# Attention scores as strips of 32 queries of four heads: one fp32 product each instead of split products per head

**Trace summary.** How to read it: one execution, slowest core, us unless ns; L and a number is a source line. 1 busy time by engine, 2 the same in 40 slices (tenths; PEclk the granted TensorE clock), 3 DMA queues, 4 the chain that set the end, 5 groups by cost and what they waited for, 6 DMA issues and landing times.

```text
span 691.0 us, 11001 instructions
## 1 busy us (share of the span) xinstructions
PE 679.1 (98%) x3488; PEld 572.5 (83%) x3488; DVE 474.1 (69%) x1132; ACT 440.1 (64%) x1217; POOL 464.2 (67%) x453
## 2 busy tenths in 40 slices
PE   7999999899999999999999999999999999999998
PEld 6888888688888888888888888888888888888875
DVE  5687677677676767676767676767676767688752
ACT  3565578777676666676766666767686767664310
POOL 6576568395858676776767676768686858487510
PEclk9999999999999999999999999999999999999999
DMA  8488854412131312131212130313132330100012
GB/s 287 146 288 308 273 178 161 182 31 95 43 89 42 95 32 96 31 95 32 96 32 95 32 97 31 96 32 97 37 106 88 89 120 1 31 1 1 1 46 77
DMA packets 44025, 64.11 MB, mean 93 GB/s; under 512 B 3648, under 2 KB 24384, under 8 KB 43968
## 3 DMA queue, kind: packets, MB, share of 16 engines
q1 hardware_dynamic: 43968, 63.41, 27.9%
HBM read 43.47 MB, written 19.92 MB: 92 GB/s over the span
## 4 chain that ended last, share of the span: by engine, by line
PE 90%; DVE 3%; ACT 3%; issue 1%; POOL 1%; DMA 1%; SPq 0%; ACTq 0%; DVEq 0%; POOLq 0%
PE ob L427 9%; PE ob L428 9%; PE ob L429 9%; PE pj L429 8%; PE pj L427 8%; PE pj L428 8%; PE pv L427 5%; PE pv L429 4%; PE pv L428 4%; PE tl L517 4%; PE sc L428 3%; PE sc L427 3%; PE sc L429 3%; PE sc L502 2%; PE tu L427 1%
## 5 line engine op out<-in xcount | busy, mean ns | idle before, releaser
L735 ACT ACTIVATE probs<-probs,row_min 128x128 f32<-128x128 f32 x256 | 101.0, 395 | 81.4 <-DVE row_min L1097 81.4
L1055 DVE TENSOR_TENSOR pj<-pj,cos_sb 128x512 f32<-128x512 f32 x64 | 44.8, 700 | 124.5 <-ACT rope_sin L665 124.5
L886 POOL TENSOR_TENSOR rope_sin<-rope_sin,sin_sb 128x512 f32<-128x512 f32 x64 | 83.1, 1298 | 58.4 <-ACT rope_sin L665 58.2
L665 ACT ACTIVATE rope_sin<-pj 64x512 f32<-64x512 f32 x128 | 75.9, 593 | 68.7 <-PE pj L429 67.8
L901 POOL TENSOR_TENSOR pT<-pT,band_sb 128x512 fp32r<-128x512 f32 x48 | 62.6, 1304 | 80.5 <-ACT pT L665 73.3
L427 PE MATMUL pj<-xT_hi,wq_hi 128*128 128x512 f32 x256 | 103.9, 406 | 0.0
L429 PE MATMUL pj<-xT_hi,wq_lo 128*128 128x512 f32 x256 | 100.3, 392 | 0.0
L428 PE MATMUL pj<-xT_lo,wq_hi 128*128 128x512 f32 x256 | 99.9, 390 | 0.0
L427 PE MATMUL ob<-wo_hi,oT 128*128 128x512 f32 x192 | 75.9, 395 | 0.0
L428 PE MATMUL ob<-wo_lo,oT 128*128 128x512 f32 x192 | 75.4, 393 | 0.0
L429 PE MATMUL ob<-wo_hi,oT 128*128 128x512 f32 x192 | 74.7, 389 | 0.0
(11 more groups left out here) (244 smaller groups left out, 1903.2 us busy)
## 6 DMA issues: line engine op xcount, KB each, us to landing
keys<-oT SPq DMA_DIRECT2D x16, 512.0 KB, 2.7
raw<-in_wq SPq DMA_DIRECT2D x32, 256.0 KB, 2.7
k_sb<-keys SPq DMA_DIRECT2D x16, 512.0 KB, 3.5
v_sb<-values SPq DMA_DIRECT2D x32, 256.0 KB, 4.1
raw<-in_wo SPq DMA_DIRECT2D x32, 256.0 KB, 2.6
values<-pT SPq DMA_DIRECT2D x10, 512.0 KB, 4.4
values<-stage SPq DMA_DIRECT2D x6, 512.0 KB, 4.9
resid<-in_x SPq DMA_DIRECT2D x8, 256.0 KB, 4.8
```

What stands on the lines that cost most here:

```text
L665: return nc.scalar.activation(dst, src, ACT.Copy)
L735: last = nc.scalar.activation(e, e, ACT.Exp, bias=row_min[:, s % SMALL, i:i + 1], scale=-1.0, accum_out=row_sum[:, s % SMALL, i:i + 1])
L886: nc.gpsimd.tensor_tensor(rope_sin[:, :], rope_sin[:, :], sin_sb[:, :], ALU.mult).then_inc(q_scaled, 1)
L1055: TT(pj_bank[s % 2][:, :], pj_bank[s % 2][:, :], cos_sb[:, :], ALU.mult).then_inc(q_turned, 1)
```

**Old kernel.**

| what | value |
|---|---|
| median of the runs | 693.57 us |
| profiled execution: its time, its span | 692.88 us, 691.0 us |
| granted TensorE clock, mean | 0.997 |
| busy share: TensorE, VectorE, ScalarE, GpSimd | 98%, 69%, 64%, 67% |
| TensorE busy from 140 to 540 us | 100.0 us of each 100 us |
| TensorE busy from 0 to 20 us | 15.5 us of 20 us |
| products of the scores, type fp32r | 192 x 3, issued 0.12 us apart |
| exponentials of ScalarE, 128x128 | 256, mean 395 ns, with 256 accumulator reads of 187 ns |
| minima of VectorE over two tiles, 128x256 | 64, mean 420 ns |
| predicated copies of VectorE, 128x128 and 128x256 | 64 of 298 ns, 64 of 438 ns |
| ScalarE's swap of a head's halves, 64x512 | 128 of 593 ns |

**Computes.**

```python
x = x + attention(layernorm(x), wq, wk, wv, wo)
x = x + ffn(layernorm(x), ...)      # base product, gate, thresholded mixture of low-rank experts

# attention
q, k, v = rope(x @ wq), rope(x @ wk), x @ wv          # 32, 8, 8 heads of 128
scores = einsum('bqhgd,bshd->bhgqs', q, k) * D ** -0.5
allowed = (j <= i) & (j > i - 128)                     # each query sees 128 keys
out = softmax(where(allowed, scores, lowest)) @ v
return out @ wo
```

**Modification.** A slot's scores are those of one block of 128 queries in all four heads, in place of four blocks of one head. The block is cut into four strips of 32 queries; the four heads' 32 queries of a strip form the 128 rows of one tile, and one fp32 product gives it over the 160 keys that the strip sees (128 keys in a unit's first block). The last 32 columns are merged into the first 32 by a predicated copy within PSUM, so that a row has 128 columns, in a rotated order of keys; the exponential reads PSUM and writes the columns back in order, in one or two pieces with a partial sum each. Scores run three slots behind (`LAG`), since they need all four heads of the unit, and the transposes of a block follow one slot after its scores. Queries and keys stay unsplit fp32, so their splits, the separate first block of keys and half of the keys' traffic are gone. Further: the order of items, weights and loads at the start, some buffers and PSUM banks of the last stage, and the place of the leftover value projections within a slot.

```diff
+STRIP = P // PER_GROUP
+STRIPS = SEQ // STRIP
+SEEN = P + STRIP
+LAG = 3
-            def scores(s):
-                u = unit_of(s)
-                k = k_sb[:, u % 2, :, :]
-                pe.wait_ge(q_lo_ready, s + 1)
-                pe.wait_ge(k_in[u % 2], 32 * (u // 2 + 1))
+            def scores(at):
+                u, i = divmod(at, QB)
+                pe.wait_ge(q_added, PER_GROUP * (u + 1))
+                pe.wait_ge(k_in[u % 2], 16 * (u // 2 + 1))
                 for p in range(2):
-                    wait(pe, scores_taken, 2 * s - 1 + p)
-                    for i in (2 * p, 2 * p + 1):
-                        if i == 0:
-                            nc.tensor.matmul(sc_bank[0][:, 0:P], q_first, k_first[:, u % 2, :],
-                                             start=True, stop=True)
-                            continue
-                        keys = slice((i - 1) * P, (i + 1) * P)
-                        mm = three(sc_bank[p][:, (i % 2) * 2 * P:(i % 2 + 1) * 2 * P], (q_hi[:, tok(i)], q_lo[:, tok(i)]),
-                                   (k[:, 0, keys], k[:, 1, keys]), True, True)
+                    wait(pe, exp_done, 2 * (at - 1) + p + 1)
+                    for k in range(2):
+                        m = 2 * p + k
+                        keys = slice(0, P) if i == 0 else slice((i - 1) * P + m * STRIP, i * P + (m + 1) * STRIP)
+                        mm = nc.tensor.matmul(sc_bank[p][:, k * 2 * P:k * 2 * P + (P if i == 0 else SEEN)],
+                                              q_place[u % 2][:, i * QB + m, :, :].rearrange("p h t -> p (h t)"),
+                                              k_sb[:, u % 2, keys], start=True, stop=True)
                     mm.then_inc(scores_done, 1)
...
             def transpose_probs(at):
-                pe.wait_ge(probs_a_ready if i < 2 else probs_b_ready, (w + 1) * PER_GROUP)
+                pe.wait_ge(probs_a_ready, at + 1)
+                pe.wait_ge(probs_b_ready, at + 1)
...
-                for h in range(PER_GROUP):
-                    mm = nc.tensor.transpose(tl_bank[:, tok(h)], tile(w, i, h), eye_sb[:, :])
+                for m in range(QB):
+                    mm = nc.tensor.transpose(tl_bank[:, tok(m)], strip(at, m), eye_sb[:, :])
...
# TensorE, order of a slot
             for s in range(SLOTS + TAIL):
...
-                if 4 <= s < SLOTS + 4 and s % QB:
-                    transpose_probs(s - 4)
+                if LAG < s <= SLOTS + LAG:
+                    transpose_probs(s - LAG - 1)
                 if s + 1 < SLOTS:
                     project_head(s + 1)
-                if 4 <= s < SLOTS + 4 and s % QB == 0:
-                    transpose_probs(s - 4)
-                if s < SLOTS:
-                    scores(s)
+                if LAG <= s < SLOTS + LAG:
+                    scores(s - LAG)
+                for n in items_at(TICKS + s):
+                    project_item(n)
...
                     out_projection(s - 5)
                 if 4 <= s < SLOTS + 4:
                     probs_v(s - 4)
-                for n in items_at(TICKS + s):
-                    project_item(n)
...
# ScalarE
-            def q_split(s):
-                act.wait_ge(q_added, s + 1)
-                wait(act, scores_done, 2 * s)
-                copy(q_first, pj_bank[s % 2][:, 0:P])
-                copy(q_hi[:, :], pj_bank[s % 2][:, :]).then_inc(q_hi_ready, 1)
...
+            def exp_strip(at, m):
+                i = at % QB
+                src = sc_bank[m // 2][:, (m % 2) * 2 * P:(m % 2) * 2 * P + P]
+                dst = strip(at, m)
+                low = row_min[:, i, m:m + 1]
+                if i == 0 or m == 0:
+                    parts = [(dst, src)]
+                elif m == 2:
+                    parts = [(dst.rearrange("p (a n) -> p a n", a=2)[:, ::-1, :], src.rearrange("p (a n) -> p a n", a=2))]
+                else:
+                    parts = [(dst[:, m * STRIP:P], src[:, 0:P - m * STRIP]), (dst[:, 0:m * STRIP], src[:, P - m * STRIP:P])]
+                for n, (to, of) in enumerate(parts):
+                    last = nc.scalar.activation(to, of, ACT.Exp, bias=low, scale=-1.0, accum_out=row_sum[:, i, m, n:n + 1])
+                return last
...
-                if 0 < s <= SLOTS:
-                    normalise(s - 1)
...
                 if s + 1 < SLOTS:
                     swap(s + 1)
-                for at in weights_at(TICKS + s):
-                    weight_split(at)
...
-                if s < SLOTS:
-                    exp_pair(s, 0)
-                    exp_pair(s, 1)
-                if s + 1 < SLOTS:
-                    q_split(s + 1)
...
+                if LAG <= s < SLOTS + LAG:
+                    exp_pair(s - LAG, 0)
+                    exp_pair(s - LAG, 1)
+                    normalise(s - LAG)
...
# VectorE
+            def merge(at, p):
+                dve.wait_ge(scores_done, 2 * at + p + 1)
+                both = sc_bank[p][:, :].rearrange("p (a n) -> p a n", a=2)
+                if at % QB == 0:
+                    TT(both[:, :, 0:P], both[:, :, 0:P], above[:, 2 * p:2 * p + 2, :], ALU.subtract)\
+                        .then_inc(strips_merged, 1)
+                else:
+                    nc.vector.copy_predicated(both[:, :, 0:STRIP],
+                                              in_strip[:, :].bitcast(I32).unsqueeze(1).to_broadcast([P, 2, STRIP]),
+                                              both[:, :, P:SEEN]).then_inc(strips_merged, 1)
+                dve.wait_ge(strips_merged, 2 * at + p + 1)
+                nc.vector.tensor_reduce(row_min[:, at % QB, 2 * p:2 * p + 2], both[:, :, 0:P], AX.X, ALU.min)\
+                    .then_inc(row_min_ready, 1)
+
+            def inverse(at):
+                dve.wait_ge(exp_done, 2 * at + 2)
+                nc.vector.tensor_reduce(sums[:, at % QB, :], row_sum[:, at % QB, :, :], AX.X, ALU.add).then_inc(sums_ready, 1)
+                dve.wait_ge(sums_ready, at + 1)
+                nc.vector.reciprocal(inv_sum[:, at % QB, :], sums[:, at % QB, :]).then_inc(inv_ready, 1)
...
# the first value products start on two of four weight tiles
+                pe.wait_ge(w_hi_ready, NTH["wv", 1] + 1)
+                for b in range(2):
+                    value_columns(b, slice(0, 2), (0, 1))
+                pe.wait_ge(w_hi_ready, NTH["wv", 3] + 1)
+                value_columns(0, slice(2, QB), (0, 1))
```

More of the change, by code:

```diff
@@ L59, in items_in_order @@
     for n in range(QB):
-        k, v = keys[QB * n:], values[QB + 3 * n:]
-        order += [k[0], k[1], v[0], k[2], v[1], k[3], v[2]] if n < QB - 1 else [k[0], k[1], v[0], k[2], k[3], v[1], v[2]]
+        order += keys[QB * n:QB * (n + 1)] + values[QB + n:QB + n + 1]
+    order += values[BLOCKS:]
     return order
@@ L69 @@
 FIRST_HEAD = 20
[L70 removed]
+IN_SLOTS = [[24, 25], [26, 27], [28, 29], [30], [31]]
 def items_at(tick):
@@ L154, in layer_kernel @@
         pT = sb("pT", [P, 2, 2, PER_GROUP * P], F32R)
+        with nc.sbuf_tensor("k_stage", [P, 4, SEQ], F32) as k_stage:
+            pass
         oT = sb("oT", [P, 2, 2, PER_GROUP * P], F32R)
@@ L180, in layer_kernel, with bank_of, strip, two_strips @@
         zT_hi, zT_lo, own_hi, own_lo = pT[:, 0, 0, :], pT[:, 0, 1, :], pT[:, 1, 0, :], pT[:, 1, 1, :]
[L181 to L186, removed]
-        lora_hT = rope_sin[:, :].rearrange("p (a b) -> p a b", a=QB)
[L189 to L195, removed]
+        k_rot, k_sin = rot[:, 0:2, :], rot[:, 2:4, :]
+        q_place = [q_even[:, :].rearrange("p (m h t) -> p m h t", m=STRIPS, h=PER_GROUP),
+                   rot[:, :, :].rearrange("p a (m h t) -> p (a m) h t", h=PER_GROUP, t=STRIP)]
+        after_heads = q_even[:, :].rearrange("p (a n) -> p a n", a=4)
+        y_place = [stage[:, 0, :], after_heads[:, 0, :], after_heads[:, 1, :]]
+        bb_sb = stage[:, 1, :]
+        bl_sb = after_heads[:, 2, :]
+        lora_rows = after_heads[:, 3, :]
+        lora_h = lora_rows.rearrange("p (a b) -> p a b", a=QB)
+        lora_hT = rope_sin[:, :].rearrange("p (a b) -> p a b", a=QB)
+        def bank_of(n):
+            return item_bank[n % 4 if n + 1 < len(ITEMS) else 1]
+        def strip(at, m):
+            return probs[:, at % QB, m, :]
+        def two_strips(at, m):
+            return probs[:, at % QB, m:m + 2, :]
         def wide_place(b):
@@ L259, in layer_kernel @@
         k_added = sem("k_added")
-        k_hi_ready = sem("k_hi_ready")
-        k_lo_ready = sem("k_lo_ready")
-        k_out = [sem(f"k_out{n}") for n in range(2)]
+        k_out = [sem(f"k_out{n}") for n in range(4)]
         v_out = [sem(f"v_out{n}") for n in range(VS)]
@@ L323, in f32, with from_strips, by_head @@
             return ap.bitcast(F32)
+        def from_strips(bank):
+            return bank[:, :].rearrange("p (m h t) -> p h m t", m=QB, h=PER_GROUP)
+        def by_head(ap):
+            return ap.rearrange("p (h m t) -> p h m t", h=PER_GROUP, m=QB)
         def weight_parts(kind, n):
@@ L382, in _ @@
```

(177 more changed lines are left out.)

199 lines of the change are left out of this document (56 added, 143 removed).

**Estimate beforehand.** The prediction took TensorE to bound the kernel through the head slots: 693.6 us, less 17 us of scores, plus 5 us of waits, less a little at the start, gives 682 us, between 673 and 696.

**Outcome.** Change in run time: -2.2%.

The changed kernel takes 679.16 us (median; 678.58 to 679.6), beside 694.17 us for the kernel before in the same rounds: a ratio of 0.978, with a 95% interval from 0.977 to 0.980, or 15.0 us less. The profiled execution spans 677.8 us, where before it spanned 691.0 us: 13.2 us less. The traces account for these 13.2 us; the rest of the 15.0 us is that the profiled execution of the kernel before, 692.88 us, lies 1.3 us under the median of its runs.

A forecast was written before the change was run, and what follows sets the result against it.

The forecast's parts named there:

- The pace is TensorE's: Through the 64 head slots TensorE is the limit: busy in every 100 us stretch, with 90% of the chain of waits.
- A slot's four fp32 products: Scores in each head slot: 1.02 us on average in place of 1.29 us, saving about 17 us in 64 slots.
- The transposes now follow one slot after the scores: Chain from scores to transposes: 4.8 us fits 5.2 us in three slots of four; the fourth waits, some 5 us in all.
- The strongest way to a slower kernel: Exponential's six pieces and hand-overs take 0.8 us more; every slot waits, 37 us in all, about 713 us; slower: chance 0.16.
- The reordered start: At the kernel's start, the new order may return 1 or 2 us of TensorE's idle time.

**Why the prediction was right.**

The main cause: TensorE was the limit in the slots, and the scores cost it 1.04 us per slot in place of 1.29, 16 us in 64 slots. That needed both parts of the change at once, the narrower window of keys and the fp32 product in place of three. With the two set apart, the four kernels took:

| | three products of the reduced type | one fp32 product |
|---|---|---|
| 256 keys (128 in the first block) | 693.6 us (the kernel before: per head, the first block in one fp32 product) | 703.9 us |
| 160 keys (128 in the first block) | 694.7 us | 679.2 us (the changed kernel) |

- *The pace is TensorE's, so a change counts by the TensorE time that it removes and the waits that it adds.* Right. With one ScalarE copy (0.62 us) and one VectorE subtraction (1.35 us) put back into 48 slots, after the splits were gone, the kernel took 678.5 us, as without them (679.2), although both engines were then about as busy as in the kernel before. With 256 keys in place of 160 in each fp32 product, it took 24.8 us more.
- *A slot's four fp32 products cost 1.02 us, and 64 slots save about 17 us.* Right; 1.04 us and 16.0 us. The estimate of 0.27 us for 160 columns came from fp32 products over 137 columns elsewhere in the kernel, 0.26 us each with the fill of their groups, and the measured step is 0.27 us.
- *The transposes now follow one slot after the scores. The chain of minimum, exponential, sum and normalising, 4.8 us from the end of the head's projection, fits into the 5.2 us of three slots of four, and misses the 4.5 us of the fourth, in which the first block of a unit is multiplied with the values, by 0.3 us: some 5 us in 16 slots.* Right in the mechanism: among the slots between the first and the last ones, only those with three value products instead of six wait. In such a slot the scores start at 413.38 us, where the head's projection ends, and the transposes at 418.05 us: 4.67 us. The wait costs TensorE 0.21 us in each of 15 slots, 3.2 us in all. With two of the six exponential pieces joined to others, these waits went and the kernel took 674.3 us.
- *The strongest way to a slower kernel: the six pieces of the exponential and their hand-overs take 0.8 us more, and every slot waits.* It didn't come: the six pieces took 2.0 us, where 2.25 us were assumed.
- *The reordered start may return 1 or 2 us of its idle time.* It returned 0.7 us up to head 1 in these traces. TensorE was busy for 3.9 us from 5 to 10 us, where before it was busy for 1.8, and the granted clock from 10 to 20 us was 1.00 in place of 0.83. But at 25 us it waits 1.1 us for VectorE. Of five other traces of kernels with the same start, three lack this wait and reach head 1 at 81.1 or 81.2 us, the others at 82.1 and 82.5, so the term lies between 0.6 and 2.0 us against the one trace of the kernel before.
- Not in the prediction: the waits at both ends. Before, the first slots had waits of 1.6 and 1.4 us at products with the values; these vanish, 3.0 us. In their place the transposes wait for the normalising, 0.6 us in the first slots and 2.4 us behind the last head, where no head's projection fills the time: 3.0 us as well. That these two cancel is luck.

The terms read from the traces, 16.0 us of scores, 0.7 us at the start and 3.0 us of early waits, less 3.2, 0.6 and 2.4 us of new waits, give 13.5 us; the two profiled executions differ by 13.2 us. Other parts of the change, as the halved traffic of the keys, were not undone by themselves; these terms leave them no gain. Of the 2.8 us by which 679.2 us lies under the 682 us forecast, 1.8 us are the wait in one slot of four, put at 5 us and measured at 3.2; for the rest no single cause is shown.

The prediction didn't ask which half of the change brings the gain. In proportion to the 0.12 us of 256 columns, three products of the reduced type over 160 keys should have been the cheapest, at about 0.85 us a slot. They took 1.30 us, and a kernel with them 694.7 us.

**What to carry to other kernels.**

Before a product is made narrower, find its floor: in these traces a small product with its own weights cost 0.11 to 0.12 us whether it had 128, 160 or 256 columns, so narrowing three split products saved next to nothing, while an fp32 product, whose two records over 160 columns cost 0.27 us, still lay above the floor and paid per column. Two halves of a change can each gain nothing or lose on their own (694.7 and 703.9 us against 693.6) and win together (679.2 us), so undo them one at a time before either is judged. When work is moved closer to its consumer, take the slot with the least other work for TensorE as the one that has to hold the chain, and look for its waits on the weight loads, where they show longer than what reaches TensorE (0.41 us for 0.21 us).

**What the runs showed of the hardware.**

The floor of the reduced-precision product was not expected: 0.108 us at 160 columns and at 128 (1.30 and 1.29 us for twelve), 0.12 us at 256, 0.23 us at 512, all at a granted clock of 1.0. An fp32 product is two records, each with a weight load of its own, and meets the same floor: 96 columns added 0.22 us beside a wider product, 128 columns cost 0.22 us, 160 columns 0.27 us, 256 columns 0.43 us. The floor goes with the loads of the 128x128 weights. In the run with 96 more columns by a second product, two records over 96 columns start 0.08 us apart, so the product itself has no fixed cost of 0.11 us, but the loads of the scores' weights start 0.11 us apart or more. And TensorE can be "100% busy" in a stretch in which it waits 0.21 us in every fourth slot: the modelled end of the matmul ahead covers the wait, and the weight loads' own rows show it.
